# Row copies into the scatter buffers: SBUF-to-SBUF DMA from SyncE in place of a VectorE copy

### Which function is being tuned?

```python
def ffn(x):                       # x is the layer-normed input, 4096 x 128
    logits = x @ gate_w + gate_b                       # 8 experts
    top_w, top_i = top_k(logits, 2)
    gw = softmax(top_w)
    combine = sum(gw * one_hot(top_i, 8))
    out = 0
    for e in range(8):
        h = gelu(x @ w1[e] + b1[e])                    # 512 wide
        out = out + combine[:, e:e+1] * (h @ w2[e] + b2[e])
    return out + gelu(x @ ws1 + bs1) @ ws2 + bs2       # the shared expert
```

### What does the change do?

The part of `rows(g)` that copies the two f16 halves of a group's rows twice into its slot is taken from VectorE. SyncE now starts two SBUF-to-SBUF transfers of 256 KB for each group, one for each choice, when the group's low halves are made and the slot is free, and in layer 0 when the attention's output matmuls are done. GpSimd waits for both transfers before it scatters the group. SyncE issues all eight pairs of a layer ahead of its wait for the routing table.

```diff
@@ SyncE, in each layer, ahead of the wait for the table
+                if layer == 0:
+                    sp.wait_ge(s["o_ready"], NG)
+                for g in range(NG):
+                    sp.wait_ge(s["xl_ready"], layer * NG + g + 1)
+                    wait(sp, scattered[g % 4], 16 * 2 * TPG * (layer * (NG // 4) + g // 4))
+                    for c in range(2):
+                        sp.dma_start(XHL[:, g % 4, :, c, 0:2 * P],
+                                     XR[:, g * TPG:(g + 1) * TPG, :]).then_inc(row_copied[g % 4], 16)
                 sp.wait_ge(s["table_ready"], layer + 1)
@@ GpSimd, scatter(g, h, slot, tiles)
                     pool.wait_ge(s["rows_ready"], layer * NG + g + 1)
+                    pool.wait_ge(row_copied[slot], 32 * (layer * (NG // 4) + g // 4 + 1))
@@ VectorE, rows(g)
                     settle(dve, s["dve_passed"])
-                    dve.tensor_copy(XHL[:, slot, :, :, 0:2 * P], XR[:, xg(g), :].unsqueeze(2).to_broadcast(
-                        [P, TPG, 2, 2 * P]))
                     dve.tensor_copy(XHL[:, slot, :, :, AT_DEST:AT_GATE].bitcast(I32),
                                     dest[:, xg(g), :].unsqueeze(3))
```

More of the change, by code:

```diff
@@ L455, in build @@
             cb_parts cbt_ready b2_loaded b2_steps scattered0 scattered1 scattered2 scattered3
+            row_copied0 row_copied1 row_copied2 row_copied3
             h1_ready hh_ready hl_ready y_ready y_copied y_turned
@@ L477, in build @@
         scattered = [s[f"scattered{i}"] for i in range(4)]
+        row_copied = [s[f"row_copied{i}"] for i in range(4)]
         result_stored = [s[f"result_stored{i}"] for i in range(RING)]
```

### What does the profiler show before the change?

How to read it: one execution, slowest core, us unless ns; L and a number is a source line. 1 busy time by engine, 2 the same in 40 slices (tenths; PEclk the granted TensorE clock), 3 DMA queues, 4 the chain that set the end, 5 groups by cost and what they waited for, 6 DMA issues and landing times.

```text
span 682.8 us, 13592 instructions
## 1 busy us (share of the span) xinstructions
PE 503.3 (74%) x3817; PEld 366.1 (54%) x3817; DVE 551.7 (81%) x1226; ACT 467.4 (68%) x939; POOL 372.8 (55%) x382
## 2 busy tenths in 40 slices
PE   1276634675768698999968678857685999999770
PEld 1133214675533245999957566645332469999560
DVE  4989756779987965999988698876786859999992
ACT  1269988799664255999958678754652669999660
POOL 5032200323487777777757622227877737777673
PEclk9999975669968799999989999988897999999996
DMA  8800000000011253455482211001114324555943
GB/s 276 224 8 0 1 0 0 1 0 1 5 40 51 52 125 95 89 98 107 105 197 49 78 62 32 1 9 40 35 49 109 99 55 96 99 104 119 231 127 133
DMA packets 95067, 51.30 MB, mean 75 GB/s; under 512 B 76026, under 2 KB 84180, under 8 KB 94996
## 3 DMA queue, kind: packets, MB, share of 16 engines
q1 hardware_dynamic: 85908, 31.67, 20.9%
q0 software_dynamic: 9088, 18.76, 9.4%
HBM read 16.27 MB, written 23.90 MB: 59 GB/s over the span
## 4 chain that ended last, share of the span: by engine, by line
PE 36%; DVE 21%; issue 16%; ACT 13%; POOL 9%; DMA 3%; SPq 1%; DVEq 0%; POOLq 0%; ACTq 0%
POOL expert_results L792 6%; PE PC L1158 5%; PE PC L1393 4%; PE PC L1343 2%; DVE big L2059 2%; PE PC L1344 2%; PE PC L1345 2%; PE PA L1176 2%; DMA RR<-expert_results 2%; PE PA L1262 2%; DVE RR L2073 2%; DVE big L1618 2%; PE PA L1264 2%; PE PA L1263 2%; PE PC L1395 2%
## 5 line engine op out<-in xcount | busy, mean ns | idle before, releaser
L792 POOL DMA_INDIRECT expert_results<-RR,DG x156 | 162.0, 1038 | 68.7 <-issue 46.6
L743 POOL DMA_INDIRECT routed_rows<-big,SLQ x128 | 143.7, 1123 | 51.9 <-issue 38.5
L1393 PE MATMUL PC<-W,big 128*128 x624 | 117.4, 275 | 20.1 <-DVE RR L2073 19.4
L1077 ACT ACTIVATE SC<-PA,B1T,scl 128x256 f32<-128x256 f32 x208 | 100.7, 573 | 19.3 <-PE PA L1377 17.2
L2062 DVE SCALAR_TENSOR_TENSOR big<-SC,scl,big 128x1024 f16<-128x1024 f32 x78 | 100.2, 1285 | 2.8
L1395 PE MATMUL PC<-W,big 128*128 x468 | 86.7, 220 | 0.0
L1393 PEld LDWEIGHTS PC<-W,big 128*128 128x128 f16 x624 | 58.1, 98 | 30.2 <-issue 25.0
L2059 DVE TENSOR_SCALAR big<-SC,scl 128x1024 f16<-128x1024 f32 x78 | 67.4, 864 | 5.8 <-ACT SC L1077 5.8
L1158 PE MATMUL PC<-QW,big 128*128 128x128 f32 x256 | 45.3, 358 | 35.4 <-DVE big L1618 19.8
L1158 PEld LDWEIGHTS PC<-QW,big 128*128 128x128 f32 x256 | 43.7, 270 | 37.4 <-DVE big L1618 21.9
L690 POOL TENSOR_TENSOR RS<-VA,halfneg 128x4 f32<-128x4 f32 x24 | 29.3, 1221 | 62.7 <-DVE VA L1660 62.6
(11 more groups left out here) (285 smaller groups left out, 1274.9 us busy)
## 6 DMA issues: line engine op xcount, KB each, us to landing
RR<-expert_results SPq DMA_DIRECT2D x16, 512.0 KB
routed_rows<-pad_zeros SPq DMA_DIRECT2D x23, 128.0 KB
expert_results<-RR,DG POOLq DMA_INDIRECT x156
X<-n_L_attn_a_hidden_states SPq DMA_DIRECT2D x2, 1024.0 KB, 6.8
big<-in_L_ffn_w SPq DMA_DIRECT2D x1, 2048.0 KB, 8.7
routed_rows<-big,SLQ POOLq DMA_INDIRECT x128, 2.5
out_x<-X SPq DMA_DIRECT2D x8, 256.0 KB
big<-routed_rows SPq DMA_TRANSPOSE x78
```

Of the source, the lines that this page charges most:

```text
L743: pool.indirect_dma_start(routed, bass.IndirectOffsetOnAxis(ap=SLQ[:, slot, t, c:c + 1], axis=0), XHL[:, slot, t, c, :].bitcast(I32), None ...
L792: pool.indirect_dma_start(results, bass.IndirectOffsetOnAxis(ap=DG[:, k, r, 0:1], axis=0), YT[:, k, r, :], None).then_inc(result_stored[k] ...
L1077: ins = act.activation(HF[:, k % 3, b * RU:(b + 1) * RU], up_out(k, b), ACT.Gelu, scale=INV1, bias=B1T[:, bass.ds(b1_at + b, 1)])
L1393: last = pe.matmul(both, hh, W2[:, :, at], start=(b == 0), stop=(b == HB - 1))
```

### What were the times without the change?

| | |
|---|---|
| median of three runs | 682.48 us (681.03 to 687.96) |
| span of the profiled execution | 682.8 us |
| VectorE (DVE) busy | 551.7 us, 81% |
| TensorE (PE) busy | 503.3 us, 74% |
| ScalarE (ACT) busy | 467.4 us, 68% |
| GpSimd (POOL) busy | 372.8 us, 55% |
| share of the chain that ended last | PE 36%, DVE 21%, issue 16%, ACT 13%, POOL 9%, DMA 3% |
| DMA, mean rate over the span | 75 GB/s |

### Faster or slower?

About level: a run takes 0.48% less time than it did.

| | before | after |
|---|---|---|
| median of 20 runs each | 683.74 us (678.09 to 688.44) | 680.90 us (674.65 to 683.84) |
| ratio to before, 95% interval | | 0.9952 (0.9930 to 0.9974) |
| span of the profiled execution | 682.8 us | 678.6 us |
| VectorE busy | 551.7 us | 541.5 us |

The kernel became 0.5% faster, about 3.3 us by the ratio. The first two fences are the page of the changed kernel: the head with part 1, then the packets of part 2 and the shares of part 4.

The account below looks back on a forecast made before the run. The prediction took VectorE's order as the bound until the first half of each layer's shared work is split, then TensorE. 682.5 - 4.1 (six copies) + 0.6 (late first group) gave about 679.0 us, range 673.5 to 684.0 us.

Parts of the forecast that it names:

- The copies leave VectorE: Both layers: the change takes 16 copies of 0.69 us off VectorE, eight in each layer, 11.0 us in all.
- Three copies on the path in layer 1, 2.1 us: Layer 1: three of its eight copies end a wait, among them that at 515.76 us; both layers together 6 x 0.69 = 4.1 us.
- the first four groups, which were said to be held back by other engines: Each layer: copies of the first four groups stand between pieces that ScalarE or GpSimd hold back, so not all count.
- Three copies on the path in layer 0, 2.1 us: Layer 0: three of its eight copies end a wait; both layers together 6 x 0.69 = 4.1 us gained.
- the copy at 230.64 us: Layer 0: this VectorE copy stands on the chain of waits, ahead of TensorE work at 235.24 us that runs back to back.
- The first copy of layer 0 late by 0.6 us: Layer 0, first group: memory is read until 179.4 us, transfers land at 184 to 185 us, delaying scatter and root; 0.6 us lost.
- all later copies are made in time: All groups but layer 0's first: copies are made long before their scatters, in free time of SyncE and the DMA engines.

### Why was the prediction right in its time and wrong in where the gain arose?

The forecast was 679.0 us, in a range of 673.5 to 684.0 us, from 682.5 - 4.1 + 0.6. Measured were 680.90 us in the median, against 683.74 us for the kernel before in as many runs, and a ratio of 0.9952. The sum said 3.5 us gained, the ratio says 3.3 us.

**The copies leave VectorE: right.** It was busy 551.7 us before and 541.5 us after, 10.2 us less.

**Three copies on the path in layer 1, 2.1 us: right in kind, the size rough.** The chain of waits before held 2.1 us of these copies in that layer, though two of its four lie in the first four groups, which were said to be held back by other engines. With DMA copies layer 1's first routed unit came 159.1 to 161.7 us behind the end of layer 0's stores, with VectorE copies 162.5 and 164.6 us, and the layer's last store 3.0 us sooner in the mean of single traces, two of which differ by 2.5 us with the same layer 1. The gain passes to the end because GpSimd, which stores the results, waits for VectorE's first result there (9.79 us before, 8.53 us after). Six operations of 1.0 us or more added to GpSimd in that layer cost nothing: 680.70 us.

**Three copies on the path in layer 0, 2.1 us: the step that failed.** It took the copy at 230.64 us for part of what sets the end, since the chain of waits passed through it, and TensorE for the bound from there on. The chain held only 1.1 us of copies in layer 0; still, 3.1 us did reach the first routed unit from before to after (86.14 to 83.01 us behind the attention's last scale, a GpSimd instruction just ahead of the change). None of it showed at the end of the layer: the last store came 207.4 us behind that scale before and 208.1 us after. GpSimd makes 64 row scatters in a layer and then stores the results, one indirect DMA about every 1.3 us; in layer 0 it went from the last scatter at 276.37 us to the first store at 277.68 us with no wait for VectorE already in the kernel before, and from its second scatter to 348 us it waited for no other engine longer than 0.3 us at a time, before or after. Only behind that did it wait for VectorE, 4.8 us before and 5.8 us after.

TensorE's earlier start then made it wait instead: over 277 to 343 us it was busy 64.2 of 66 us, before 66.0. It waited because GpSimd's queue holds the routed phase in a second way: SyncE loads the row numbers and weights of the fourth routed unit only when the last row scatter has landed, at 277.25 us in the changed kernel. SyncE waited 7.4 us for that, before 5.1 us; with six operations added to GpSimd in layer 0 it waited 10.7 us, and TensorE stood still for 9.3 us. Which of the two, GpSimd's stores or this landing, ends last wasn't tested apart; both come with the end of the scatters. That the queue is the bound shows in the time: these six operations of at least 1.04 us made the changed kernel 5.8 us slower (686.65 us), nearly all of their length. Less work points the same way: with two roots of 1.04 us taken off the queue the median was 2.65 us lower (678.25 us), with overlapping intervals, and the last store of layer 0 came 2.6 us sooner, although the first routed unit came no sooner.

By the Trainium skill, "GPSIMD Engine Reference", section "Key points", GpSimd is the only choice for indirect DMAs; in the changed kernel's trace all 128 scatters and 156 stores are on it, at 1.11 and 1.05 us each. By "Perfetto Trace Analysis" of the Trainium skill, section "DMA Instruction — SWDGE (GPSIMD)", the end shown for such an instruction is that of writing the descriptors, not of the data's movement; the trace agrees, with 1.0 us shown where the landing takes 2.5 us from issue in the kernel before. So GpSimd is bound here by making transfers and not by waiting for them.

**The first copy of layer 0 late by 0.6 us: right in kind, smaller.** The transfers could only start when the attention's last matmuls had read the memory. The pair landed at 183.0 us, 3.7 us behind its first issue, not at 184 to 185, and the first scatter started 3.28 us behind the attention's last scale, against 3.05 us with VectorE's copy: 0.23 us lost, on the queue that sets layer 0. It also used up the 0.6 us by which VectorE had the scatter's indices ready sooner. That all later copies are made in time was right: GpSimd waited for a copy only once in the whole kernel, 1.9 us at this first scatter. The Trainium skill, "DMA: Bandwidth & Descriptors", section "Anatomy of one DMA — SWDGE (gpsimd) path", fits a DMA that GpSimd issues as about 2.0 us plus the bytes at 436 GB/s, which makes an estimate of 2.6 us for 256 KB. These transfers come from SyncE and not from GpSimd; they took 2.6 us at least, 3.3 us in the median and 4.9 us at most. In layer 0 the first eight were issued within 6.4 us.

**Main cause.** The change is worth about 3 us because VectorE's copies delayed layer 1's first routed result, for which GpSimd waited (9.79 us before, 8.53 us after); in layer 0 the same relief of VectorE brought nothing that these runs show, since GpSimd's queue has no gap there until 348 us, and six more operations on it cost 5.8 us. That the total came so near the forecast was luck: a gain of 2.1 us in layer 0 didn't come, while the gain in layer 1 (3.0 us in single traces, 2.1 forecast) and the loss at the first copy (0.2 us, 0.6 forecast) were each better than forecast. What stays open: the split by layers in time. With the DMA copies in layer 1 alone the ratio was 0.9966 (0.9934 to 0.9997), in layer 0 alone 0.9982 (0.9953 to 1.0011), and these intervals don't part the two. The split rests on the six operations added to GpSimd, which cost 5.8 us in layer 0 and nothing in layer 1, on the unbroken queue in the traces and on the stage lengths.

### What carries over to other kernels?

Where one engine works through a queue in order, look at the seam between two stages of it, in every repetition of the stage: whether it waits there, and for whom. If it doesn't wait, work taken off the engines that feed it is lost in that stage, even if the chain of waits passes through them; two equal layers can differ in this. Look as well for other engines that wait for the end of the queue, as SyncE does here. Adding a few operations of known length to the suspected engine, once in each stage, shows its slack with a larger effect than undoing the change does. A cost near their whole length, as the 5.8 us here, means that there was hardly any slack.

### What did the runs show of the hardware?

- SyncE's 32 transfers of 256 KB within SBUF added 8.4 MB and 16,895 packets (59.69 against 51.30 MB, 111,962 against 95,067) beside the scatters, and GpSimd's were no slower in these two executions: a row scatter took 1.105 us in the mean after, 1.123 us before. Between 179 and 184 us the engines moved 186 GB/s, before none.
- The same indirect DMA takes 0.95 to 1.95 us of GpSimd with no wait shown, and the 64 scatters of one layer spread with it: 71.1 to 73.4 us of busy time in layer 0 in six kernels without a load there. Where GpSimd sets the time, this spread is as large as the effect looked for.
